# An LSTM recurrence on one core: f's inputs in one column, o's last input moved, 1 + tanh o inside the scan of the low part

### What does this kernel compute?

```
xW = einsum('ntd,dg->ntg', x, Wx) + b           # x: (2, 1024, 256)
def step((h, c), xw_t):
    a = xw_t + h @ Wh                           # 256 x 1024
    i, f, o = sigmoid of a's first three quarters; g = tanh of the last
    c = f * c + i * g
    h = o * tanh(c)
return x + hs
```

### Which lines change?

f's three input parts now go into one column by three matmuls (they went into two columns by two), so that f's scan has two elements per sum where it had three. Two of o's three input parts are still put before h is there; the third is put behind i's products, ahead of o's. tanh o is written straight into a column of the scan that makes h's low part: per element that scan now starts with -1 subtracted (which gives 1), and goes on with tanh o, tanh c and the scale, so that the operation 1 + tanh o of its own is gone. The semaphore of the high part counts once per step instead of twice. The block size of the products of xW gets a name, BLOCK = 1, at which they are as before.

```diff
-        sum_by = sb("sum_by", [P, N, X_PARTS])
+        sum_f_by = sb("sum_f_by", [P, N, 2])
+        sum_g_by = sb("sum_g_by", [P, N, 3])
...
-        f_sums = f_sum_bank[:, 0:N * X_PARTS]
-        f_sum = f_sums[:, 2::X_PARTS]
+        f_sums = f_sum_bank[:, 0:N * 2]
+        f_sum = f_sums[:, 1::2]
+        tanh_o = low_by[:, :, 1]
...
+        h_high_out = h_minus[:, 2::4]
...
-            def put_one(ps, g, u, start):
-                for part in range(X_PARTS):
-                    mm = pe.matmul(ps, ident[:], xw_sb[:, :, u // HALF, g:g + 1, u % HALF, part], start=(start and part == 0),
-                                   stop=(not start and part == X_PARTS - 1), skip_group_check=True)
+            def put(ps, g, u, start, parts=range(X_PARTS)):
+                for part in parts:
+                    mm = pe.matmul(ps, ident[:], xw_sb[:, :, u // HALF, g, u % HALF, part],
+                                   start=(start and part == 0), stop=(not start and part == X_PARTS - 1), skip_group_check=True)
...
-                put_beside(f_ps, F, u_next, True)
+                put(f_ps[:, :, 1], F, u_next, True)
...
-                put_one(i_ps, I, u_next, True)
+                put(i_ps[:, :, 0], I, u_next, True)
                 pe.wait_ge(tanh_o_done, t + 1)
-                put_one(o_ps, O, u_next, True)
-                pe.wait_ge(h_hi_done, 2 * (t + 1))
+                put(o_ps[:, :, 0], O, u_next, True, range(2))
+                pe.wait_ge(h_hi_done, t + 1)
                 low_weights(f_ps, F)
...
                 low_part(i_ps, I).then_inc(i_done, 1)
+                put(o_ps[:, :, 0], O, u_next, False, range(2, X_PARTS))
                 high_part(o_ps, w_hi, O)
...
-                act.activation(tanh_o[:], o_ps[:, :, 0], ACT.Tanh, scale=unscale_reg)\
+                act.activation(tanh_o, o_ps.rearrange("p m j b -> p (m j b)"), ACT.Tanh, scale=unscale_reg)\
...
-                act.activation(low_by[:, :, 1], cell, ACT.Tanh, scale=0.5).then_inc(tanh_c_again, 1)
+                act.activation(low_by[:, :, 2], cell, ACT.Tanh, scale=0.5).then_inc(tanh_c_again, 1)
...
+            dve.memset(h_minus[:, 1::4], -1.0).then_inc(cleared, 1)
...
-                dve.tensor_tensor_scan(f_sums, sum_flat, f_cols, 0.0, ALU.mult, ALU.add).then_inc(f_sum_done, 1)
+                dve.tensor_tensor_scan(f_sums, flat(sum_f_by), f_cols, 0.0, ALU.mult, ALU.add).then_inc(f_sum_done, 1)
...
-            def open_o(t):
-                dve.wait_ge(tanh_o_done, t + 1)
-                dve.tensor_scalar(low_by[:, :, 2], o_tanh, 1.0, None, ALU.add).then_inc(h_hi_done, 1)
...
-                dve.scalar_tensor_tensor(out=h_parts[:, 1], in0=tanh_o[:], scalar=1.0,
-                                         in1=tanh_c.rearrange("p (m b) -> p m b", b=B),
+                dve.scalar_tensor_tensor(out=h_high_out, in0=tanh_o, scalar=1.0, in1=tanh_c,
                                          op0=ALU.add, op1=ALU.mult).then_inc(h_hi_done, 1)
...
-                open_o(t)
                 h_high(t)
```

More of the change, by code:

```diff
@@ L19 @@
 AHEAD = 2
+BLOCK = 1
 LAG = 2
@@ L78, in lstm_residual @@
         h_all = sb("h_all", [P, 36], F16)
-        sum_by = sb("sum_by", [P, N, X_PARTS])
+        sum_f_by = sb("sum_f_by", [P, N, 2])
+        sum_g_by = sb("sum_g_by", [P, N, 3])
         h_ring = sb("h_ring", [P, U, M, B])
-        tanh_o = sb("tanh_o", [P, M, B])
         c_half = sb("c_half", [P, N])
@@ L95, in lstm_residual, with flat @@
         xw_ps = bank("xw_ps")
-        f_cols, g_cols = (a[:, 0:N * X_PARTS] for a in (f_bank, g_bank))
-        f_ps, g_ps = (a.rearrange("p (m b s) -> p m s b", m=M, s=X_PARTS) for a in (f_cols, g_cols))
+        def flat(columns):
+            return columns[:].rearrange("p n e -> p (n e)")
+        f_cols, g_cols = f_bank[:, 0:N * 2], g_bank[:, 0:N * 3]
+        f_ps, g_ps = (a.rearrange("p (m b s) -> p m s b", m=M, b=B) for a in (f_cols, g_cols))
         i_ps, o_ps = (a[:, 0:M * B].rearrange("p (m j b) -> p m j b", m=M, j=1) for a in (i_bank, o_bank))
-        f_sums = f_sum_bank[:, 0:N * X_PARTS]
-        f_sum = f_sums[:, 2::X_PARTS]
-        tanh_f = f_sum_bank[:, N * X_PARTS:N * (X_PARTS + 1)]
+        f_sums = f_sum_bank[:, 0:N * 2]
+        f_sum = f_sums[:, 1::2]
+        tanh_f = f_sum_bank[:, N * 2:N * 3]
         scan_out = c_bank[:, 0:N * 3]
         cell = c_bank[:, 2:N * 3:3]
-        tanh_c = tanh_c_bank[:, 0:N]
-        g_sums = tanh_c_bank[:, N:N * (1 + X_PARTS)]
-        g_sum = g_sums[:, 2::X_PARTS]
         scan_by = c_bank[:, N * 3:N * 6]
         scan_i = scan_by[:, 1::3]
+        tanh_c = tanh_c_bank[:, 0:N]
+        g_sums = tanh_c_bank[:, N:N * 4]
+        g_sum = g_sums[:, 2::3]
+        tanh_o = low_by[:, :, 1]
+        blocks = [(r, min(r + BLOCK, R)) for r in range(AHEAD, R, BLOCK)]
+        chunks_ps = xw_ps[:, 0:C * AHEAD * UB].rearrange("p (c n) -> p c n", c=C)
         h_low_out = h_all[:, 0:N * 4]
         h_minus = h_all[:, 19:19 + N * 4]
+        h_high_out = h_minus[:, 2::4]
         h_parts = h_all[:].rearrange("p (s x) -> p s x", s=2)[:, :, 3:18:4].rearrange("p s (m b) -> p s m b", m=M)
@@ L237, in low_part, with input_product, step @@
                 return mm
-            def input_product(chunk, k, ts, n):
+            def input_product(out, chunk, k, first, last):
                 m, g = divmod(chunk, 4)
-                return pe.matmul(xw_ps[:, chunk * n * B:(chunk + 1) * n * B], w_tile(wx_sb, m, g, k),
-                                 x_sb[:, ts, k, :], start=(k == 0), stop=(k == KD - 1))
-            def step(r, u, inputs):
+                return pe.matmul(out, w_tile(wx_sb, m, g, k), x_sb[:, LAG + first * U:LAG + last * U, k, :],
+                                 start=(k == 0), stop=(k == KD - 1))
+            def step(r, u):
                 t = r * U + u
@@ L250, in step @@
                 pe.wait_ge(f_sum_done, t + 1)
-                put_beside(f_ps, F, u_next, True)
+                put(f_ps[:, :, 1], F, u_next, True)
                 pe.wait_ge(g_sum_done, t + 1)
                 put_beside(g_ps, G, u_next, True)
-                if inputs:
-                    chunk, k = divmod(u, KD)
+                j, n = divmod(t, BLOCK * U)
+                if n < C * KD and blocks[j:]:
+                    chunk, k = divmod(n, KD)
                     if t == 0:
@@ L259, in step @@
                     elif k == 0:
-                        pe.wait_ge(xw_read, C * r + chunk)
-                    mm = input_product(chunk, k, slice((r + AHEAD) * U + LAG, (r + AHEAD + 1) * U + LAG), U)
+                        pe.wait_ge(xw_read, C * j + chunk)
+                    mm = input_product(chunks_ps[:, chunk, 0:BLOCK * UB], chunk, k, *blocks[j])
                     if k == KD - 1:
@@ L285, in _ @@
                 for k in range(KD):
-                    mm = input_product(chunk, k, slice(LAG, LAG + AHEAD * U), AHEAD * U)
+                    mm = input_product(chunks_ps[:, chunk], chunk, k, 0, AHEAD)
             mm.then_inc(xw_done, 1)
@@ L302, in _ @@
             pe.wait_ge(xw_cut, 1)
-            put_beside(f_ps, F, 0, False).then_inc(f_done, 1)
+            put(f_ps[:, :, 1], F, 0, False).then_inc(f_done, 1)
             put_beside(g_ps, G, 0, False).then_inc(g_done, 1)
-            put_one(i_ps, I, 0, False).then_inc(i_done, 1)
-            put_one(o_ps, O, 0, False).then_inc(o_done, 1)
+            put(i_ps[:, :, 0], I, 0, False).then_inc(i_done, 1)
+            put(o_ps[:, :, 0], O, 0, False).then_inc(o_done, 1)
             pe.wait_ge(w_lo_done, 1)
@@ L310, in _ @@
             for t in range(T - 1):
-                step(t // U, t % U, t < (R - AHEAD) * U)
+                step(t // U, t % U)
         @block.scalar
@@ L344, in cell_tanh, with input_sums @@
                 act.activation(tanh_c, cell, ACT.Tanh, scale=0.5).then_inc(tanh_c_done, 1)
-                act.activation(low_by[:, :, 1], cell, ACT.Tanh, scale=0.5).then_inc(tanh_c_again, 1)
[L347 to L352, removed]
+                act.activation(low_by[:, :, 2], cell, ACT.Tanh, scale=0.5).then_inc(tanh_c_again, 1)
+            def input_sums(j, chunk):
+                first, last = blocks[j]
+                act.wait_ge(xw_done, 1 + C * j + chunk + 1)
+                act.activation(xw_whole[:, first:last, :, chunk].rearrange("p r q n -> p (r q) n"),
+                               chunks_ps[:, chunk, 0:BLOCK * UB].rearrange("p (h n) -> p h n", n=HALF * B),
                                ACT.Identity, bias=bias_sb[:, chunk:chunk + 1], scale=scale_a[:, 0:1]).then_inc(xw_read, 1)
-            act.wait_ge(cleared, 12)
+            act.wait_ge(cleared, 15)
             act.wait_ge(bias_scaled, 3)
             for t in range(T):
-                if t >= KD and t % KD == 0 and t // KD <= C * (R - AHEAD):
-                    input_sums(t // KD - 1)
+                j, n = divmod(t - KD, BLOCK * U)
+                if 0 <= j < len(blocks) and n < C * KD and n % KD == 0:
+                    input_sums(j, n // KD)
```

(40 more changed lines are left out.)

### Where does the old version spend its time?

One profiled execution on the slowest core, in us unless ns is written; L12 is line 12 of the kernel. 1 busy time (PEld: TensorE's weight loads), 2 busy tenths in 40 slices (PEclk: granted clock), 3 DMA queues, 4 the chain that ended last, 5 costly groups with the idle time before them and its releaser, 6 DMA issues.

```text
span 1863.7 us, 123078 instructions
## 1 busy us (share of the span) xinstructions
PE 1848.1 (99%) x53210; PEld 1842.8 (99%) x53210; DVE 1329.0 (71%) x9825; ACT 920.8 (49%) x6645; POOL 5.8 (0%) x8
## 2 busy tenths in 40 slices
PE   8999999999999999999999999999999999999998
PEld 8999999999999999999999999999999999999997
DVE  5777777777777777777777777777777777777776
ACT  3445444555555554455454555444554445544543
POOL 1000000000000000000000000000000000000000
DMA  2000000000000000000000000000000000000000
GB/s 93 4 5 4 4 4 5 4 4 5 4 4 4 4 4 5 4 4 4 4 26 5 4 4 4 4 4 4 5 4 15 5 4 4 4 4 4 5 14 6
DMA packets 2241, 14.17 MB, mean 8 GB/s; under 512 B 416, under 2 KB 672, under 8 KB 1568
## 3 DMA queue, kind: packets, MB, share of 16 engines
q1 hardware_dynamic: 1696, 6.30, 0.9%
HBM read 4.20 MB, written 2.10 MB: 3 GB/s over the span
## 4 chain that ended last, share of the span: by engine, by line
PE 98%; DVE 1%; issue 0%; DMA 0%; ACT 0%; POOLq 0%; SPq 0%; POOL 0%; DVEq 0%
PE xw_ps L241 25%; PE o_ps L229 12%; PE i_ps L229 12%; PE f_ps L216 7%; PE f_ps L222 6%; PE g_ps L222 6%; PE g_ps L216 6%; PE o_ps L235 6%; PE i_ps L235 6%; PE o_ps L209 4%; PE i_ps L209 3%; PE f_ps L204 2%; PE g_ps L204 2%; PE g_ps L205 1%; PE f_ps L205 1%
## 5 line engine op out<-in xcount | busy, mean ns | idle before, releaser
L241 PE MATMUL xw_ps<-x_sb,wx_sb 128*128 128x32 f32 (+1 forms) x2016 | 616.5, 401 | 6.9 <-DVE wx_sb L366 6.9
L241 PEld LDWEIGHTS xw_ps<-x_sb,wx_sb 128*128 128x128 f32 x2016 | 505.9, 312 | 6.9 <-DVE wx_sb L366 6.9
L331 ACT ACTIVATE f_sum_ps<-f_sum_ps 128x4 f32<-128x4 f32 x1024 | 161.8, 158 | 668.6 <-DVE f_sum_ps L469 668.6
L229 PE MATMUL i_ps<-h_all,w_hi 128*128 128x2 f16 x4092 | 393.0, 165 | 0.0
L209 PEld LDWEIGHTS i_ps<-xw_sb,ident 128*128 128x128 bf16 x3072 | 372.9, 174 | 0.0
L469 DVE TENSOR_TENSOR_SCAN f_sum_ps<-sum_by,f_ps 128x12 f32<-128x12 f32 x1024 | 191.8, 187 | 242.2 <-PE f_ps L222 206.3
L229 PEld LDWEIGHTS i_ps<-h_all,w_hi 128*128 128x128 f16 x4092 | 266.2, 104 | 0.0
L491 DVE TENSOR_SCALAR low_by<-tanh_o 128x4 f32<-128x4 f32 x1024 | 176.4, 172 | 125.7
L216 PE MATMUL f_ps<-h_all,w_lo 128*128 128x2 f16 x4092 | 263.0, 169 | 1.9
L478 DVE SCALAR_TENSOR_TENSOR scan_plus<-f_sum_ps,c_half 128x4 f32<-128x4 f32 x1024 | 168.5, 165 | 121.6 <-ACT f_sum_ps L331 0.2
L222 PE MATMUL g_ps<-h_all,w_hi 128*128 128x4 f16 x4092 | 253.4, 168 | 0.0
(11 more groups left out here) (82 smaller groups left out, 4908.9 us busy)
## 6 DMA issues: line engine op xcount, KB each, us to landing
x_sb<-x_p SPq DMA_DIRECT2D x1, 1984.0 KB, 10.3
wx_sb<-w_x SPq DMA_DIRECT2D x1, 1024.0 KB, 5.2
wh_sb<-w_h SPq DMA_DIRECT2D x1, 1024.0 KB, 7.0
out_p<-out_sb SPq DMA_DIRECT2D x1, 1020.0 KB, 4.1
out_p<-out_sb SPq DMA_DIRECT2D x1, 512.0 KB, 2.9
out_p<-out_sb SPq DMA_DIRECT2D x1, 448.0 KB, 2.7
out_p<-out_sb SPq DMA_DIRECT2D x1, 68.0 KB, 1.6
x_sb<-x_p SPq DMA_DIRECT2D x1, 64.0 KB, 4.9
```

What stands on the lines that cost most here:

```text
L229: pe.matmul(ps[:, m, 0], w_tile(w, m, g, k), h_parts[:, 1, k], start=False, stop=False, skip_group_check=True)
L241: return pe.matmul(xw_ps[:, chunk * n * B:(chunk + 1) * n * B], w_tile(wx_sb, m, g, k), x_sb[:, ts, k, :], start=(k == 0), stop=(k == KD - 1))
L331: act.activation(tanh_f, f_sum, ACT.Tanh, scale=unscale_reg).then_inc(tanh_f_done, 1)
```

### What were the times without the change?

| what | value |
|---|---|
| median of three runs | 1863.44 us |
| the profiled execution's own time | 1865.5 us |
| its span | 1863.7 us |
| TensorE matmul (PE) | 1848.1 us busy, 99% of the span, 53,210 instructions |
| VectorE (DVE) | 1329.0 us busy, 71%, 9,825 instructions |
| ScalarE (ACT) | 920.8 us busy, 49%, 6,645 instructions |
| chain that ended last | PE 98%, DVE 1% |
| granted TensorE clock | 1.000 |

### What was predicted before the run?

The prediction took TensorE to set the 1.80 us step in about 991 of 1,023 steps; one more matmul at 0.026 us in each adds 26 us to 1863.4 us, giving 1889 us, in a range of 1877 to 1893 us.

### Faster or slower?

The edit cost 1.0% of the run time.

The changed kernel takes 1881.81 us (median of five runs, 1881.79 to 1883.32) against 1863.44 us before. The means of the runs have a ratio of 1.0101, with a 95% interval of 1.0087 to 1.0116; the ratios further down are of means too.

The account below looks back on a forecast made before the run.

Parts of the forecast that it names:

- The price of the matmul: f's inputs, three matmuls for two: one more per step at 0.026 us, 991 steps, 26 us.
- What set the step: TensorE was to set the 1.80 us step in the first 991 or so of 1,023 steps, with no gap.
- slack of 0.01 us: Possible hidden TensorE time per step; with it 10 us of the 26 us would not be paid, hence the lower bound.
- the last steps: Steps without input products: high part of h starts 0.03 us after tanh c ended, so removing the operation frees at most rounding.
- The moved product and the removed operation: o's last input product behind i's costs TensorE nothing in sum; dropping 1 + tanh o on VectorE ends no wait.
- The rival that ended faster: Chain through the state shortens by 0.01 us per step, extra matmul fits a hidden gap: 1853 us; chance of faster 0.09.

### Why the prediction had the direction right and the sum 7 us too high

The main cause of the loss is one matmul. f's inputs in one column need three matmuls where two columns needed two, and this alone, put into the kernel before, gives the whole loss: 1881.96 us, against 1881.81 us for the full change. The full change with f's two matmuls put back took 1869.26 us, and the kernel before took 1869.04 us in the same runs (1863.44 us in the first).

Point by point:

- **The price of the matmul was right.** The forecast took the cadence, the time from one small matmul to the next: 0.21 us for eight, so 0.026 us in each of 991 steps, 26 us, whatever the columns. One matmul of zeros on top of f's three took the time from 1881.96 us (f's three matmuls alone) to 1908.76 us, 26.8 us. The Trainium skill, TensorEngine Tiling (Array Packing), section Instruction Overhead, says that a matmul has about 60 cycles of overhead and that one with a free dimension of 1 has the latency of one with 60. The page speaks of latency; of the cadence the traces show the same, in that matmuls of 2 and of 4 columns follow each other at 0.026 to 0.027 us.
- **What set the step was wrong, and so the sum was 7 us too high.** The forecast held that TensorE set the step with no gap, because the matmul that waits for the high part of h (the part that the next step's matmuls read first) starts one cadence after the one ahead of it. In fact the chain through the state, from one h through the gates to the next, set it: taking a matmul away from the kernel before left its time at 1869.51 against 1869.04 us. TensorE's own work in a step is 1.8133 us after the change, less 0.0266 us for the added matmul: 1.7867 us. The kernel before took 1.7966 us a step, so TensorE waited 0.0099 us in it, 9.8 us over 991 steps. The extra matmul first filled this wait and then cost the remaining 0.0167 us. The forecast had named such a slack of 0.01 us, but as a bound of its range and not as the likely case: the range held because of that bound.
- **Where the wait was to be read.** It stood in the profile before the change, in two places. The start of the matmul that waits looked on time, and the wait lengthened its recorded duration: the matmuls of f with w_lo (a small part of the weights), the first of which waits, took 263.0 us as a group, with a mean of 169 ns, beside 251.7 us and 166 ns for the same number and shape of matmuls for g. The difference of 11.3 us fell to 1.5 us after the change. The Trainium skill, Perfetto Trace Analysis, in its section on the Tensor Engine Instruction, calls the profiled end of a TensorE instruction an estimate from the instruction's size and a delay of SBUF. Here the durations of one shape differed by 3 ns in the mean, so the size alone did not give them. The excess tells that there is a wait, but not always how long it is: with one matmul less in the kernel before, TensorE waited 1.7998 - (1.7867 - 0.0266) = 0.0397 us a step, 39 us over 991 steps, and the excess was 24.4 us; the rest showed as a later start. The second place was the last steps, which the forecast used only for the VectorE operations: without the product of xW, 0.47 us of TensorE work, they took 1.796 us a step, and those in the middle 1.7966 us. So the chain through the state alone took as long as a step.
- **The moved product and the removed operation gave nothing, as forecast.** With these two alone the ratio to the kernel before was 1.000 (0.9991 to 1.001). After the change the high part of h still waited for tanh c, with VectorE idle for 0.23 us ahead of it.
- **The shorter sum was worth a little that the forecast did not count.** In the last steps, where TensorE has time left, a step took 1.792 us with the two-element sum and 1.800 us with three elements. Over about 31 steps this is 0.2 us. In the other 991 steps TensorE's order hides it.
- **The rival that ended faster did not come,** in which the extra matmul fits into a gap that the trace hides. The gap was there, 0.010 us, but the matmul needs 0.0266.

That the medians differ by 18.4 us and the traced steps by 16.5 goes back to the profiled execution of before, 2 us above its median. On the chip of the experiments f's part alone cost 12.9 us (1881.96 against 1869.04), since there the kernel before itself was slower. This fits the same account: with f's two matmuls a step took 1.8000 us there, so the wait was 0.0133 us, and the rest of the matmul's price, 0.0133 us in 991 steps, is 13.2 us.

### What carries over to other kernels?

When two limits lie close together, an engine that looks full may still be waiting: compare the mean duration of the instruction that waits with that of the same shape elsewhere, and the length of a step with that of a step in which the engine has less to do, before pricing work added to it. An operation taken off one engine and a matmul put on another are not an even trade when the first lies beside the chain and the second on it. With matmuls as small as these the count is the price, so where TensorE has next to no time left, merging columns to shorten a VectorE sum must not add a matmul.

### What did the runs show of the hardware?

The kernel before took 1863.44 us in the first runs and 1869.04 us beside the experiments, while kernels with f's three matmuls took 1881.81 and 1881.96 us. A step set by the chain across engines thus varied by 5.6 us over the run from one set of runs to the other (1.7966 us in the one trace of before, 1.8000 us in that of the change without f's part), and one set by TensorE's matmuls stayed within 0.2 us (1.8133 and 1.8134 us). The traces say a little more. By the starts of f's sums, one per step, the kernel before had steps of two lengths, 505 of 1.799 to 1.800 us and 517 of 1.792 to 1.794 us; in the change without f's part all but one of 1,022 took 1.799 to 1.800 us. So the slower runs have more steps of the longer kind, as far as these two traces go. What makes a step take the longer time was not tried and stays open.
